# The first edge pass of a graph network: edge numbers spread by the loading DMA, features spread before the transposes

### Which function is being tuned?

```python
def fctp_messages(x, e, W1, W2, W3, W4):
    xs, xv = _split(x, MUL0_N, MUL1_N)          # [E, 64], [E, 32, 3]
    es, ev = _split(e, MUL0_E, MUL1_E)          # [E, 8],  [E, 8, 3]
    inv_sqrt2 = 1.0 / np.sqrt(2.0)
    s1 = jnp.einsum('ea,eb,abc->ec', xs, es, W1) * (1.0 / np.sqrt(MUL0_N * MUL0_E))
    s2 = jnp.einsum('eai,ebi,abc->ec', xv, ev, W2) * (1.0 / (np.sqrt(3.0) * np.sqrt(MUL1_N * MUL1_E)))
    out_s = (s1 + s2) * inv_sqrt2
    v1 = jnp.einsum('ea,ebi,abc->eci', xs, ev, W3) * (1.0 / np.sqrt(MUL0_N * MUL1_E))
    v2 = jnp.einsum('eai,eb,abc->eci', xv, es, W4) * (1.0 / np.sqrt(MUL1_N * MUL0_E))
    out_v = (v1 + v2) * inv_sqrt2
    return jnp.concatenate([out_s, out_v.reshape(out_v.shape[0], -1)], axis=-1)
row, col = (edge_index[0], edge_index[1])
tp = fctp_messages(node_features[col], edge_attr_tensor, W1, W2, W3, W4)
messages = tp @ Wm + bm
agg = jax.ops.segment_sum(messages, row, num_segments=N_NODES)
upd = jnp.concatenate([node_features, agg], axis=-1) @ Wu + bu
```

### What does the change do?

The edge numbers are now copied over partitions by the DMA that loads them: ten loads in a group, each of whose rows of 512 numbers is written to 32 or 64 partitions (`ES2`, `EV4`, `ES4`). The 26 spreading matmuls, their 0/1 matrix and the ring of banks are gone. The rows of features are spread by ScalarE before the transposes (each scalar twice, each vector component four times), so a group has 16 transposes of 128 columns where it had 8, and 4 copies from PSUM. Products are 8 VectorE instructions in a group (two of 128x1024, six of 128x1536) where they were 26 of 96 or 128x512; contractions are 22 `float32` matmuls with 128 rows, where they were 26. `t3` is two `float32` matmuls instead of four `fp32r`, and is read from PSUM. The scatter of a group runs two groups later on GpSimd instead of one. The host lays out the edge numbers and weights to fit. The diff, cut:

```diff
 PACKS = {
     "n0": {"lin": (97, 2 * D)},
-    "e0": {"w1": (P, 4 * S), "w2": (96, 8 * S), "w4": (96, 8 * 96),
-           "wm_s": (HALF, 2 * P), "wm_v": (HALF, 2 * 97), "wu": (HALF, 2 * D), "sum": (P, V),
-           "w3": (P, 2 * P), "gather": (P, 26 * P)},
+    "e0": {"w1": (P, 4 * S), "w2": (P, 2 * S), "w4": (P, 2 * V), "wm_s": (HALF, 2 * P), "wm_v": (HALF, 2 * 97),
+           "wu": (HALF, 2 * D), "sum": (P, V), "w3": (P, 2 * P)},
     "e1": {"fc1": (P, P), "fc2": (P, 2 * P), "l1": (P, 2 * P), "l2": (P, 2 * (D + 1 + V))},
...
-        EA = [sbuf(nc, ctx, f"e0_ea{b}", [64, GR]) for b in range(2)]
...
-        T3 = [sbuf(nc, ctx, f"e0_t3{b}", [P, 2, GR]) for b in range(2)]
...
+        two = lambda tag, shape: [sbuf(nc, ctx, f"e0_{tag}{b}", shape) for b in range(2)]
+        ES2, ES4, EV4 = two("es2", [P, 4, GR]), two("es4", [P, 2, GR]), two("ev4", [P, 2, 3, GR])
+        VE, VX = sbuf(nc, ctx, "e0_ve", [P, 2, 3, GR]), sbuf(nc, ctx, "e0_vx", [P, 2, 3, GR])
+        XX, XS, XV = two("xx", [P, T, 4 * P]), two("xs", [P, GR]), two("xv", [P, 3, GR])
+        US, UV = two("us", [P, GR]), two("uv", [97, GR])
...
-        ring = banks(nc, ctx, "e0_ring", 4)
+        T3 = banks(nc, ctx, "e0_t3", 2)
         AS, AV = banks(nc, ctx, "e0_acc", 2)
+        out = banks(nc, ctx, "e0_out", 2)
...
-                        if at.within(1, n):
-                            sc.add(pool, at.back(1), t)
-                walk(pool, n, body, lag=1, ahead=2)
+                        if at.within(2, n):
+                            sc.add(pool, at.back(2), t)
+                walk(pool, n, body, lag=2, ahead=2)
...
+                def copied(at):
+
+                    cols = bass.ds(at.g * GR, GR)
+                    if at.has(2):
+                        sp.wait_ge(contracted.sem, contracted.at(at.back(2), 2))
+                    for j in range(2):
+                        x = d["ea32"][0:8, cols].rearrange("(c j) e -> j c e", j=2)[j:j + 1, :, :]
+                        sp.dma_start(ES2[at.b][j::2, :, :], x.broadcast_to([S, 4, GR])).then_inc(es2_in.of(at), 16)
+                    if at.has(2):
+                        sp.wait_ge(contracted.sem, contracted.at(at.back(2), 6))
+                    for j in range(4):
+                        x = d["ea32"][8:32, cols].rearrange("(j k) e -> j k e", j=4)[j:j + 1, :, :]
+                        sp.dma_start(EV4[at.b][j::4, :, :, :].rearrange("p c i e -> p (c i) e"),
+                                     x.broadcast_to([V, 6, GR])).then_inc(ev4_in.of(at), 16)
+                    if at.has(2):
+                        sp.wait_ge(made.sem, made.at(at.back(2)))
+                    for j in range(4):
+                        x = d["ea32"][0:8, cols].rearrange("(c j) e -> j c e", j=4)[j:j + 1, :, :]
+                        sp.dma_start(ES4[at.b][j::4, :, :], x.broadcast_to([V, 2, GR])).then_inc(es4_in.of(at), 16)
+
...
-                    if at.has(2):
-                        sp.wait_ge(rest.sem, rest.at(at.back(2)))
-                    for h in range(2):
-                        sp.dma_start(EA[at.b][32 * h:32 * h + 32, :], d["ea32"][:, bass.ds(at.g * GR, GR)]
-                                     ).then_inc(ea_in.of(at), 16)
+                    copied(at)
...
+                def spread_out(at):
+
                     act.wait_ge(ga.here.of(at), ga.here.at(at))
-                    act.activation(XX[at.b][:, :, 0:P].rearrange("p t (r a) -> p t r a", r=2),
-                                   ga.rows[at.b][:, :, 0:S].unsqueeze(2).broadcast_to([P, T, 2, S]), ACT.Copy
+                    if at.has(2):
+                        act.wait_ge(turned.sem, turned.at(at.back(2)))
+                    x = ga.rows[at.b]
+                    act.activation(XX[at.b][:, :, 0:P].rearrange("p t (a j) -> p t a j", j=2),
+                                   x[:, :, 0:S].unsqueeze(3).broadcast_to([P, T, S, 2]), ACT.Copy
                                    ).then_inc(spread.sem, 1)
-                    act.activation(XX[at.b][:, :, P:224].rearrange("p t (i a) -> p t i a", i=3),
-                                   ga.rows[at.b][:, :, S:D].rearrange("p t (a i) -> p t i a", i=3), ACT.Copy
-                                   ).then_inc(spread.sem, 1)
...
+                def turned_out(at, k):
+                    if k == 0 and at.has(2):
+                        act.wait_ge(made.sem, made.at(at.back(2)))
+                        act.wait_ge(t3_done.sem, t3_done.at(at.back(2)))
+                    act.wait_ge(turned.sem, turned.at(at, k + 1))
+                    o = XS[at.b][:, :] if k == 0 else XV[at.b][:, k - 1, :]
+                    act.activation(o, front[k % 2][:, :], ACT.Copy).then_inc(x_ready.sem, 1)
...
+                def body(at):
+                    more = not at.last(n)
+                    if at.has(1):
                         finish(at.back(1))
-                    if not at.last(n):
-                        start(at.next())
-                    else:
+                    if more:
+                        turned_out(at.next(), 0)
+                        turned_out(at.next(), 1)
+                    if more:
+                        turned_out(at.next(), 2)
+                        turned_out(at.next(), 3)
+                    if at.has(1):
+                        sc.act(act, at.back(1))
+                    scalar_sums(at)
+                    vector_sums(at)
+                    if at.within(-2, n):
+                        spread_out(at.back(-2))
...
-                    for s, (r, _, other, _, _, _, _) in enumerate(sources):
-                        dve.wait_ge(pr.filled.sem, pr.filled.at(at, s + 1))
-                        k = pr.tile_read(s)
-                        if k > 0 or at.has(1):
-                            dve.wait_ge(pr.contracted.sem, pr.contracted.at(at, k))
-                        x = other[0][at.b][0:r, :] if len(other) == 1 else other[0][at.b][0:r, other[1], :]
-                        dve.tensor_tensor(pr.tile(s)[0:r, :], pr.bank(s)[0:r, :], x, ALU.mult
-                                          ).then_inc(pr.multiplied.sem, 1)
+                def scalars(at, h):
+
+                    if h == 0:
+                        dve.wait_ge(es2_in.of(at), es2_in.at(at))
+                        dve.wait_ge(x_ready.sem, x_ready.at(at, 1))
+                        apart(core, dve, at)
+                    o = ES2[at.b][:, 2 * h:2 * h + 2, :]
+                    dve.tensor_tensor(o, o, XS[at.b][:, :].unsqueeze(1).broadcast_to([P, 2, GR]), ALU.mult
+                                      ).then_inc(made.sem, 1)
...
+                def vectors_of_edge(at, q):
+
+                    if q == 0:
+                        dve.wait_ge(ev4_in.of(at), ev4_in.at(at))
+                    if at.has(1):
+                        dve.wait_ge(contracted.sem, contracted.at(at.back(1), 3 + q))
+                    dve.wait_ge(t3_done.sem, t3_done.at(at, q + 1))
+                    apart(core, dve, at)
+                    dve.tensor_tensor(VE[:, q, :, :], EV4[at.b][:, q, :, :],
+                                      T3[q][:, :].unsqueeze(1).broadcast_to([P, 3, GR]), ALU.mult
+                                      ).then_inc(made.sem, 1)
...
+                    o = EV4[at.b][:, c, :, :]
+                    dve.tensor_tensor(o, o, XV[at.b][:, :, :], ALU.mult).then_inc(made.sem, 1)
...
+                def vectors_of_node(at, c):
+
+                    if c == 0:
+                        dve.wait_ge(es4_in.of(at), es4_in.at(at))
+                    if at.has(1):
+                        dve.wait_ge(contracted.sem, contracted.at(at.back(1), 7 + c))
+                    apart(core, dve, at)
+                    dve.tensor_tensor(VX[:, c, :, :], XV[at.b][:, :, :],
+                                      ES4[at.b][:, c, :].unsqueeze(1).broadcast_to([P, 3, GR]), ALU.mult
+                                      ).then_inc(made.sem, 1)
+
+                def body(at):
+                    for h in range(2):
+                        scalars(at, h)
+                    if at.has(1):
+                        sc.index_of(dve, at.back(1))
+                    for q in range(2):
+                        vectors_of_edge(at, q)
+                    sc.dve(dve, at)
+                    for c in range(2):
+                        dots(at, c)
+                    sc.place(dve, at)
+                    for c in range(2):
+                        vectors_of_node(at, c)
+                    dve.wait_ge(z_here.of(at), z_here.at(at))
+                    apart(core, dve, at)
+                    dve.tensor_copy(core.z["dst"][:, bass.ds(at.g * T, T)], ZG[at.b][:, :]).then_inc(z_kept.sem, 1)
+                    if at.last(n):
+                        sc.index_of(dve, at)
...
+                def turn(at, k):
+                    if k == 0:
+                        pe.wait_ge(spread.sem, spread.at(at))
+                    if k < 2:
+                        if at.has(1):
```

(172 more changed lines are left out.)

78 lines of the change are left out of this document (18 added, 60 removed).

### What did one profiled run look like?

One profiled execution on the slowest core, in us unless ns is written; L12 is line 12 of the kernel. 1 busy time (PEld: TensorE's weight loads), 2 busy tenths in 40 slices (PEclk: granted clock), 3 DMA queues, 4 the chain that ended last, 5 costly groups with the idle time before them and its releaser, 6 DMA issues. The chain is left out here.

```text
span 7567.9 us, 126424 instructions
## 1 busy us (share of the span) xinstructions
PE 6882.8 (91%) x34308; PEld 3821.4 (50%) x34308; DVE 5918.3 (78%) x11628; ACT 3057.2 (40%) x7256; POOL 3192.3 (42%) x2650
## 2 busy tenths in 40 slices
PE   8889999997878699988886979999999999999998
PEld 7844444443555588875664963333333333333332
DVE  6767777775666599983333859999999999999997
ACT  6732222222887577765453852222222222222221
POOL 6235555553777444337775012333333333333331
PEclk9999999998998888888887989999999999999999
DMA  8932222221444444444443878888888888888886
GB/s 294 345 94 39 38 36 38 38 39 32 70 68 70 93 160 160 160 141 70 67 68 77 298 252 282 278 275 279 279 271 275 278 278 271 276 279 276 276 279 204
DMA packets 687561, 1344.42 MB, mean 178 GB/s; under 512 B 171709, under 2 KB 288509, under 8 KB 687097
## 3 DMA queue, kind: packets, MB, share of 16 engines
q1 hardware_dynamic: 485560, 1067.57, 40.8%
q0 software_dynamic: 180320, 177.17, 14.0%
q10 hardware_dynamic: 21600, 98.75, 3.6%
HBM read 1037.24 MB, written 305.84 MB: 177 GB/s over the span
## 5 line engine op out<-in xcount | busy, mean ns | idle before, releaser
L1904 PE MATMUL e_acc<-e_rs,e_w 128*64 128x512 f32 x3136 | 926.8, 603 | 5.0 <-DVE e_rs L1812 5.0
L1812 DVE TENSOR_TENSOR e_rs<-e_rs,e_a 128x2048 f32<-128x2048 f32 x392 | 893.6, 2280 | 18.8 <-DMA e_rs<-e_spill_s 18.8
L475 POOL DMA_INDIRECT e_b<-table_H,e3d_gi x196 | 356.4, 1818 | 1104.4 <-PE e_front L1844 1059.3
L956 PE MATMUL e_acc<-e_f,e_w 96*96 96x512 f32 (+3 forms) x2548 | 796.9, 606 | 0.0
L1904 PE MATMUL e_acc<-e_rv,e_w 128*64 128x512 f32 x2352 | 781.0, 597 | 0.0
L1806 DVE TENSOR_TENSOR e_ft<-e_tb,e_a 128x1536 f32<-128x1536 f32 x392 | 685.9, 1750 | 96.9 <-PE e_tb L1889 96.9
L1913 PE MATMUL e_acc<-e_ft,e_w 128*32 128x512 f32 x4704 | 751.6, 598 | 0.0
L584 POOL DMA_INDIRECT out_x<-e_so,e_si x196 | 339.2, 1731 | 962.4 <-ACT e_so L572 726.3
L1818 DVE TENSOR_TENSOR e_rv<-e_rv,e_a 128x1536 f32<-128x1536 f32 x392 | 685.4, 1749 | 0.5 <-DMA e_rv<-e_spill_v 0.5
L1806 DVE TENSOR_TENSOR e_ft<-e_tb,e_xv 128x1536 f32<-128x1536 f32 x392 | 684.0, 1745 | 0.0
L885 DVE TENSOR_TENSOR e_f<-e_ring,e_xv 96x512 f32<-96x512 f32 x784 | 499.3, 681 | 92.3 <-PE e_ring L948 85.5
(11 more groups left out here) (203 smaller groups left out, 15117.3 us busy)
## 6 DMA issues: line engine op xcount, KB each, us to landing
e_rs<-e_spill_s SPq DMA_DIRECT2D x784, 512.0 KB, 6.5
e_rv<-e_spill_v SPq DMA_DIRECT2D x1568, 192.0 KB, 5.9
table_H<-n_h ACTq DMA_DIRECT2D x98, 640.0 KB
e_xv<-e_spill_v SPq DMA_DIRECT2D x196, 192.0 KB
table_AGG<-n_zero ACTq DMA_DIRECT2D x49, 648.0 KB
n_a<-table_AGG SPq DMA_DIRECT2D x98, 324.0 KB, 4.2
n_x<-in_X SPq DMA_DIRECT2D x49, 640.0 KB
table_X<-n_y SPq DMA_DIRECT2D x49, 640.0 KB
```

Of the source, the lines that this page charges most:

```text
L475: pool.indirect_dma_start(self.rows[at.b][:, t, 0:self.width], None, self.core.d[self.table], bass.IndirectOffsetOnAxis(ap=self.index[at.b ...
L956: pe.matmul(acc[r0:r0 + lhs.shape[1], :], lhs, pr.tile(m)[0:r, :], start=start, stop=True, skip_group_check=True).then_inc(pr.contracted.s ...
L1812: dve.tensor_tensor(RS[c % 4][:, :, :], RS[c % 4][:, :, :], A0[at.b][:, :].unsqueeze(1).broadcast_to([P, 4, GR]), ALU.mult).then_inc(ss_ma ...
L1904: ins = pe.matmul(AS[S * half:S * (half + 1), :], lhs, rhs, start=j < 2, stop=True, skip_group_check=True)
```

### How fast was the old version?

| | before |
|---|---|
| median of 3 runs | 7559.72 us (7558.16 to 7561.35) |
| profiled execution: its own time / span of its trace | 7569.5 / 7567.9 us |
| busy in the whole span, PE / DVE / ACT / POOL | 91% / 78% / 40% / 42% |
| moved by DMA in the whole span | 1344.42 MB, mean 178 GB/s |
| `edges0`, from 405 to about 1810 us, DMA rate from 560 to 1750 us | 38 GB/s |
| `edges3`, the last pass, DMA rate from 4900 to 5300 us | 280 GB/s |

### Did it help?

Slower: a run takes 3.8% more time than it did.

The kernel became slower: 7853.52 us median (7844.57 to 7862.26, 4 runs) against 7560.53 us. The ratio is 1.0385, with a 95% interval of 1.0367 to 1.0403. The profiled execution took 7862.3 us, its span is 7860.5 us.

The account below looks back on a forecast made before the run. GpSimd's 17.9 us was taken as the floor; a two-group loop gave 19 us a group, traffic 2 more, about 21. Saving 7 us in 49 groups, 343 us, plus a few from the smaller weight pack: 7215 us, range 7110 to 7370.

Parts of the forecast that it names:

- floors of the engines: First edge pass, per group: TensorE about 16 us, VectorE about 16.5 us, GpSimd 17.9 us, the last taken as the floor.
- one loop over two groups: First edge pass: VectorE's group, attribute gathers, ScalarE spreading, transposes, VectorE's group again; about 38 us for two, 19 us a group.
- GpSimd's four steps: First edge pass: scatter-add, row gather and attribute gather take 4.47 us a step, four steps 17.9 us a group.
- 16 was estimated: TensorE in the first edge pass: 22 contractions about 9 us, with transposes, `t3`, mixing and merging 16 us a group.
- 16.5 was estimated: VectorE in the first edge pass: six products 10.5 us, two 2.3, comparisons and placing 3.5; about 16.5 us a group.
- The traffic term: First edge pass: new loads of 3.1 MB a group hold up about one scatter-add, 2 us more a group.
- The way to the slower side: First edge pass: every scatter-add waits 10.2 us under DMA traffic, a group takes 41 us, kernel near 8200 us; slower 0.04.

### Why was the prediction wrong?

The change rewrote the first edge pass. The forecast was 7215 us, a gain of 345 us with 0.94 for faster; the kernel came out at 7853.5 us, 293 us slower than 7560.5 us.

**The main cause.** A loop of one group through GpSimd and VectorE, made by where two small copies stand in VectorE's program. The index of a scatter-add is copied after the first products of VectorE's group and waits until the adds of three groups back have landed; these adds stand on GpSimd behind an attribute gather that waits for the last copy of VectorE's previous group. So 22.2 us of GpSimd and its transfers, and 13.3 us of VectorE, follow one another: 35.5 us a group against 27.9 before. The loop was cut at both ends. With the index copy moved to the end of VectorE's group alone, the kernel took 7343.6 us; with the copy that lets GpSimd go moved ahead of the index copy alone, it took 7329.5 us. Either one move takes over 500 us away, makes the kernel faster than before and brings it into the range of the forecast.

**The step that failed.** The forecast listed the floors of the engines and one loop over two groups, and took the largest, 19 us, with 2 us for traffic. It claimed that GpSimd's four steps, 17.9 us a group, become the floor. That GpSimd could run beside VectorE was taken for granted. The scatter index, which VectorE copies and GpSimd frees, was left out of the loops altogether. In its place the runs showed a loop of 35.5 us: 22.2 us of GpSimd's four steps up to the last landed add, and then 13.3 us of VectorE. The kernel before had the same loop, but the index copy and the `z_kept` copy (the one that lets GpSimd go) stood 0.3 us apart, so it was only GpSimd's part long and fitted into 27.9 us. The diff shows the two copies at opposite ends of VectorE's group.

**What was right.** The work shrank as costed. TensorE is busy for 307 of 600 us at 35.4 us a group, which is 18 us a group, partly at a lower clock, where 16 was estimated. VectorE's 259 of 600 us are 15.3 us of busy time; 16.5 was estimated. GpSimd's steps did set the pace once the loop was cut, though at 23.7 to 24.1 us a group, and the program outside the pass moved by 7 and 3 us only.

**The traffic term.** The forecast put 2 us a group on scatter-adds held by the new transfers. With nearly all of the copies left out the changed kernel took 7745.8 us, 2.2 us a group less. The size was right for this kernel: in its trace one add in a group is held, mostly for 2 to 3.3 us. It was worked out for a pass that GpSimd paces, though, and there it varies: about 1.1 us a group with the index copy moved, while with the `z_kept` copy moved two adds in a group are held, 3.4 us in all. The way to the slower side that the forecast named, all four adds held for 10.2 us by the transfers, did not occur; the kernel ended there for another reason.

**A term that was missing.** With the index copy moved a group took 24.1 us and not 21. I estimate about 20 us for the undisturbed loop (four steps of 4.47 us, the landing of the last add, two copies), and the transfers add about 1.1. The rest goes with GpSimd's own indirect transfers, which are longer while VectorE multiplies two operands from SBUF: on average 1.28 us for a row gather instead of 0.99, with the scatter-adds and attribute gathers 2.8 us a group. The rows show this side by side in the trace; no run changed VectorE's operands. The steps of 4.47 us that the forecast used were measured beside products with one operand in PSUM, and the change itself moved most products to SBUF. The Trainium skill states this contention in the page "GPSIMD Engine Reference", section 1, Specifications: GpSimd's interfaces to SBUF are shared with VectorE, and contend with instructions that have two SBUF inputs. The trace agrees: 2.38 us beside such a product, 0.99 us beside one that reads PSUM.

**The clock.** TensorE, at a granted clock of 0.74 in the pass, was not the cause. Moving one small VectorE copy changed none of TensorE's work and gave 510 us, and the clock went up to 0.85 with it. The low clock follows from the waits.

**Why the later scatter-add is there.** With it alone put back to one group later, the kernel took 7656.1 us, 30.7 us a group: VectorE no longer waited for the adds, but the first add then waited 10 us for finished rows, which ScalarE makes only after copying transposes that need GpSimd's next gathers. So the delay cuts that ring, but with the index copy early in VectorE's group it closes the other one; with the delay kept and the index copy moved, both are cut or short.

What stays open: how much of the remaining 24 us a group would go if GpSimd's steps were shorter, and what the transfers cost with the `z_kept` copy moved. No run changed GpSimd's work, and none left the copies out there.

### What carries over to other kernels?

When a change moves a wait by a group, or moves two small instructions apart that belong to opposite ends of a handshake, write down each ring of waits that closes over one group and add its legs; a floor by engine says nothing while engines take turns. A sign in the profile is a tiny instruction with large idle time ahead of it while no engine is busy all the time, as here, where the busiest had 51%. And when products move from PSUM to SBUF, GpSimd's indirect transfers have to be costed anew.

### What did the runs show of the hardware?

The first contractions after VectorE's wait ran at a lower clock. The timeline of TensorE in the changed kernel has them after 16.68 us of idle time:

```profile
1221.10 3.63 PE L988 MATMUL e_acc<-e_ve,e_w 128*32 128x512 f32 x12 [16.68 <-DVE e_ve L908]
```

Six such contractions (12 records) took 1.92 us later in the same group. The 3.63 us here include a wait between the two products that feed them; but the second half alone, from its weight load at 1222.77 to its end at 1224.73, took 1.96 us, twice as long as three later ones. The windows view of TensorE shows the granted clock of the two stretches:

```profile
core 0: us, PE busy (x), PEclk, DMA share, GB/s
1221.00:1225.00 4.00, 3.90 (x14) 0.50 0.33 126
1227.00:1231.00 4.00, 4.00 (x18) 1.00 0.00 0
```

Behind the wait it was at its lower level, 1.2 GHz; it was back at 2.4 GHz once TensorE had been busy again. Over the pass the granted clock was 1.00 before, 0.74 after, and 0.85 with the index copy moved; since TensorE was on neither leg of the loop of the changed kernel, this cost little.

Ten loads that each spread rows of 512 numbers over 32 or 64 partitions, 3.1 MB a group, ran beside 12 indirect transfers at a DMA share of 0.42 to 0.60 and cost 1.0 to 2.2 us a group. One scatter-add in a group was held by them in the changed kernel and two with the `z_kept` copy moved, by 0.5 to 3.9 us each; with nearly all of the copies left out, hardly any was. The last pass of the kernel before had shown an add released only 10.2 us after the one ahead began.
